# Full-array products of a chunk run in two blocks instead of ten visits

**Profiler page.** The page is one execution under the profiler, slowest core; times in us unless marked ns, Lnnn a source line. Parts: engine busy times, 40 slices in busy tenths (PEclk is TensorE's granted clock), DMA queues, the critical chain, the costliest instruction groups (busy, mean ns, idle before and its releaser), DMA issues.

```text
span 1712.6 us, 56243 instructions; the slowest of 8 cores (1692.0 to 1712.6 us)
## 1 busy us (share of the span) xinstructions
PE 1558.5 (91%) x23442; PEld 798.2 (47%) x23442; DVE 1302.1 (76%) x2717; ACT 1076.3 (63%) x2046; POOL 427.8 (25%) x512
## 2 busy tenths in 40 slices
PE   3799999999899999999999999999999999987399
PEld 1534454445454544444445445445444445442166
DVE  4699878888687787788887787897887886963243
ACT  2347776776576775677776677777776775855010
POOL 3413222232332232231231333142123232210000
PEclk9879999999999999999999999999998999998689
DMA  4231223232323233122143242242222233214220
GB/s 112 87 96 48 58 76 115 63 96 91 113 74 114 58 85 110 54 80 73 50 126 97 74 132 75 62 125 69 69 75 67 77 117 89 79 63 91 53 60 5
DMA packets 111488, 139.50 MB, mean 81 GB/s; under 512 B 41570, under 2 KB 72922, under 8 KB 111105
## 3 DMA queue, kind: packets, MB, share of 16 engines
q1 hardware_dynamic: 108641, 135.31, 27.2%
q10 hardware_dynamic: 2592, 0.59, 0.2%
HBM read 102.00 MB, written 33.05 MB: 79 GB/s over the span
## 4 chain that ended last, share of the span: by engine, by line
PE 70%; DVE 8%; DMA 8%; SPq 7%; ACT 5%; issue 3%; POOL 0%; ACTq 0%; DVEq 0%
PE score L999 16%; PE two L990 16%; PE wsum L1010 15%; PE aux L935 5%; PE aux L958 5%; DVE mxs L1537 4%; PE aux L979 4%; PE score L1191 3%; ACT Pt L1279 3%; DMA K<-qkp 2%; DMA Q<-cT 2%; PE aux L945 1%; SPq L566 1%; SPq L658 1%; SPq L568 1%
## 5 line engine op out<-in xcount | busy, mean ns | idle before, releaser
L1537 DVE TENSOR_REDUCE mxs<-two 128x1 f32<-128x512 f32 x1536 | 1022.9, 683 | 250.9 <-PE two L990 241.2
L1279 ACT ACTIVATE Pt<-score 128x512 f32<-128x512 f32 x1536 | 893.4, 598 | 416.9 <-PE score L999 401.4
L999 PE MATMUL score<-Q,K 111*32 111x512 bf16 x6144 | 625.8, 389 | 58.7 <-DMA Q<-cT 20.5
L990 PE MATMUL two<-K,Q 108*32 108x512 bf16 x6144 | 616.1, 390 | 18.3 <-DVE mxs L1537 16.8
L1010 PE MATMUL wsum<-Pt,Vh 128*32 128x256 f32 x6144 | 464.3, 384 | 0.3 <-ACT Pt L1279 0.3
L999 PEld LDWEIGHTS score<-Q,K 111*32 111x32 bf16 x6144 | 173.0, 96 | 320.9 <-ACT Pt L1279 174.3
L1010 PEld LDWEIGHTS wsum<-Pt,Vh 128*32 128x32 f32 x6144 | 199.5, 112 | 144.5 <-issue 12.1
L990 PEld LDWEIGHTS two<-K,Q 108*32 108x32 bf16 x6144 | 177.1, 97 | 173.2 <-DVE mxs L1537 75.1
L1816 POOL CAST parts<-resid 128x512 bf16<-128x512 f32 (+1 forms) x63 | 31.8, 505 | 415.7 <-DVE resid L1530 415.7
L935 PE MATMUL aux<-x_split,w_split 128*128 128x512 f32 (+1 forms) x322 | 115.5, 459 | 1.2 <-POOL x_split L1759 1.2
L1800 POOL TENSOR_TENSOR OPc<-OPc,Rb 120x396 f32<-120x396 f32 (+2 forms) x66 | 65.6, 1028 | 156.5 <-DMA tq<-t_pad 156.5
(11 more groups left out here) (183 smaller groups left out, 1071.2 us busy)
## 6 DMA issues: line engine op xcount, KB each, us to landing
qkp<-parts SPq DMA_DIRECT2D x48, 384.0 KB, 3.1
Q<-qkp SPq DMA_DIRECT2D x96, 108.0 KB
K<-qkp SPq DMA_DIRECT2D x96, 108.0 KB
o_pad<-On SPq DMA_DIRECT2D x384, 20.6 KB
blocks<-t_pad SPq DMA_DIRECT2D x112, 65.8 KB, 2.3
blocks<-t_pad SPq DMA_DIRECT2D x56, 131.5 KB, 2.8
Q<-qkp SPq DMA_DIRECT2D x96, 72.0 KB
K<-qkp SPq DMA_DIRECT2D x96, 72.0 KB
```

The source lines that it names most:

```text
L990: last = mm(maxima_bank(e)[32 * j:32 * j + 32, :], Q6[0:PROD, b, i * P + 32 * j:i * P + 32 * j + 32], K6[0:PROD, b, half * BANK:(half + 1) ...
L999: last = mm(score[half][32 * j:32 * j + 32, :], K6[:, b, i * P + 32 * j:i * P + 32 * j + 32], Q6[:, b, half * BANK:(half + 1) * BANK], sta ...
L1279: act.activation(Pt[:, i % 4, half * BANK:(half + 1) * BANK], score[half][:, :], ACT.Exp, scale=SCALE).then_inc(exp_done, 1)
L1537: dve.tensor_reduce(mxs[:, n % 2, half, i:i + 1], maxima_bank(e), AX_X, ALU.max).then_inc(max_done, 1)
```

**Old kernel.**

| what | value |
|---|---|
| time, median of three | 1716.11 us |
| the profiled execution | 1714.36 us, span of its slowest core 1712.6 us |
| busy: TensorE / VectorE / ScalarE / GpSimd | 1558.5 / 1302.1 / 1076.3 / 427.8 us |
| row maxima (L1537, VectorE), 1536 of them | mean 683 ns, idle before them 250.9 us |
| exponentials (L1279, ScalarE), 1536 of them | mean 598 ns, idle before them 416.9 us |
| Q/K products (L935) into aux, 322 | 115.5 us |
| V products (L958) into aux, 644 | 92.2 us |

**Computes.**

```python
t = gn(x)                                # group norm, 4 images, 32 channels, 64 x 64
for wr, br, wqkv, we, be in layers:      # three layers
    cols = unfold(t)                     # 288 x 4096: 3x3 taps
    cols_n = layernorm_cols(cols, ln_g, ln_b)
    xr = einsum('bdn,ed->ben', cols_n, wr) + br        # 288 -> 144
    q, k, v = split(xr.T @ wqkv.T, 3)                  # 8 heads of 18, 4 spans of 1024 tokens
    attn = softmax(einsum('bhsnd,bhsmd->bhsnm', q, k) * 18 ** -0.5)
    o = einsum('bhsnm,bhsmd->bhsnd', attn, v)
    t = fold(einsum('ben,fe->bfn', o, we) + be + cols)
x = x + gn(x) + elu(conv3x3(t, conv_w, conv_b))
x = x + L1(gn(x))                        # a convolution whose weights depend on the pixel
```

**Modification.** All fourteen Q/K products of a chunk stand at q = 14 (before: two or three at each of 9, 10, 11, 14, 15, 16), and all twenty-eight V products at q = 24 (before: seven at each of 21, 22, 24, 25). The scaling of the first Q/K tile moves from q = 13 to 15, its rounding from 14 to 16, its residue and the parts made of it from 15 to 18, its store from 20 to 22. The first of the two value evictions moves from 23 to 25.

```diff
@@ sync
-                    if q in (20, 24, 27):
-                        store_part(g, (20, 24, 27).index(q))
+                    if q in (22, 24, 27):
+                        store_part(g, (22, 24, 27).index(q))
@@ tensor
-                    if q in (9, 10, 11, 14, 15, 16):
-                        m = (9, 10, 11, 14, 15, 16).index(q)
-                        qkv(g, m // 3, m % 3, folds_before(slot))
+                    if q == 14:
+                        for t in range(2):
+                            for third in range(3):
+                                qkv(g, t, third, folds_before(slot))
                     if q == 18:
                         qkv_rest(g)
                         turn_rstd(g)
-                    if q in (21, 22, 24, 25):
-                        j = (24, 25, 21, 22).index(q)
-                        if j == 2:
-                            pe.wait_ge(ct_ready, turns_before(slot))
-                        v_tokens(g, j)
+                    if q == 24:
+                        pe.wait_ge(ct_ready, turns_before(slot))
+                        for j in (2, 3, 0, 1):
+                            v_tokens(g, j)
@@ scalar
-                    if q in (14, 18, 21):
-                        high_part(g, (14, 18, 21).index(q))
+                    if q in (16, 18, 21):
+                        high_part(g, (16, 18, 21).index(q))
-                    if q in (23, 26):
-                        take_v(g, (26 - q) // 3)
+                    if q in (25, 26):
+                        take_v(g, 26 - q)
@@ vector
-                        if half == (q != 17) and q in (13, 17, 20):
-                            scale(g, (13, 17, 20).index(q))
-                        if half and q in (15, 19, 22):
-                            residue(g, (15, 19, 22).index(q))
+                        if half == (q != 17) and q in (15, 17, 20):
+                            scale(g, (15, 17, 20).index(q))
+                        if half and q in (18, 19, 22):
+                            residue(g, (18, 19, 22).index(q))
@@ gpsimd
-                    if q in (15, 19, 22):
-                        t = (15, 19, 22).index(q)
+                    if q in (18, 19, 22):
+                        t = (18, 19, 22).index(q)
```

**After the run.** The edit cost 1.1% of the run time.

The changed kernel takes 1740.77 us (median of five runs) beside 1717.93 us for the kernel before in the same rounds; the ratio, from which runs with a disturbed die are left out, is 1.0111, with a 95% interval of 1.0075 to 1.0147. The change made the kernel slower by about 1.1%.

A forecast was written before the change was run, and what follows sets the result against it. It took TensorE as nearly full where the change acts, VectorE and ScalarE close behind. Of 2.1 x 21 = 44 us saved, about 85% is given back, leaving some 6 us: 1,710 us, range 1,680 to 1,742.

The forecast's parts named there:

- What the blocks save TensorE: Q/K and V products in the main loop: merged visits save 1.5 and 0.6 us a chunk, 44 us over 21 chunks.
- partly free already: The three Q/K visits leaving the inverse deviations, 10 us in which VectorE was always busy, were said to be partly free.
- The share given back: Main loop: about 85% of the 44 us of TensorE time saved was expected to be lost again, leaving some 6 us.
- idle time in each of the two blocks: During each block of wide products, VectorE was put at 2 us idle and ScalarE at 3 us.
- The way to the other side: Both engines' idle time in 42 blocks costs 1.6 us each instead of 0.9, giving 1,739 us; slower had chance 0.38.

**Why the prediction was wrong.**

The forecast was 1,710 us, likelier faster than slower; the kernel takes 1740.77 us. The range, 1,680 to 1,742 us, held it at its very edge, and that was luck: the cause had no place in the forecast.

**What the blocks save TensorE was right.** The forecast was 3.5 us for the fourteen Q/K products in one run, about 1.5 us less than in six visits, and 0.6 us less for V: 2.1 us a chunk. In an undisturbed chunk of the changed kernel (TensorE's timeline):

```profile
603.52 0.40 PE L999 MATMUL score<-Q,K 111*32 111x512 bf16 x4
603.86 3.53 PE L935 MATMUL aux<-x_split,w_split 128*128 128x512 f32 x14
607.32 0.40 PE L990 MATMUL two<-K,Q 108*32 108x512 bf16 x4
...
622.88 0.39 PE L999 MATMUL score<-Q,K 111*32 111x512 bf16 x4
623.21 3.35 PE L958 MATMUL aux<-w_split,x_split 128*128 128x144 f32 x28
626.49 0.40 PE L990 MATMUL two<-K,Q 108*32 108x512 bf16 x4
```

From narrow group to narrow group, less 0.22 us for the narrow one, Q/K takes 3.58 us and V 3.39, some 2.2 us less than the visits in all. A visit of three took 1.01 us before, so a product costs (3.58 - 1.01) / 11 = 0.23 us, and a visit some 0.3 us more, which goes with the change of shape. The Trainium skill says in "TensorEngine Tiling (Array Packing)", section "Key Properties", that changing the tiling mode drains TensorE; an extra cost of 0.3 us for each visit agrees with that.

**The step that failed: the three Q/K visits that leave q = 9 to 11 "were partly free already", because VectorE is full there; the wait for K behind them stood in the sum at nothing.** Three slots on, at q = 14, lies the start of a step, where TensorE needs the rows of Q and K that are loaded for two steps ahead. In seven of the 21 chunks these loads are issued right behind the thirteen transfers of a fold load, and TensorE waits for them, for K above all. There the visits did useful work in time that otherwise is idle; moved to q = 14 they come after the wait. The waits for K grew from 13.8 to 28.9 us a core. Behind the long ones the granted clock fell to 0.50, and a block of 3.53 us took up to 5.26. Together the seven steps of eight slots in which this happens took 25.3 us more, against 25.4 us for the whole loop. Moving the very same block one slot, ahead of that wait, took the kernel from a ratio of 1.0111 to one of 0.9946 to the kernel before: this is the main cause, shown by undoing it alone. Three short visits behind the wait, with no block at all, still lost 0.60%. The waits for K and for the row offsets c were in the trace of before (17.1 and 20.5 us on its slowest core), and the forecast named neither. Nor did VectorE make the visit at q = 9 free: its two products were priced at 0.75 us, and the slots 2 to 10 of a chunk, from which they are gone, became 0.75 us shorter.

**The share given back was too small.** The forecast let 85% of 44 us be given back. Away from the load waits it was more than all: a chunk gains 0.75 us in slots 2 to 10, and loses 0.47 in 10 to 18, to which two products moved from there, and 0.68 in 18 to 26, so 0.4 us net loss where 2.1 us of TensorE time had been saved. What the traces show for it is VectorE, whose idle time in each of the two blocks the forecast had put at 2 us. VectorE's timeline in that chunk:

```profile
607.77 0.69 DVE L1537 TENSOR_REDUCE mxs<-two 128x1 f32<-128x512 f32 x1 [3.22 <-PE two L990]
...
626.94 0.69 DVE L1537 TENSOR_REDUCE mxs<-two 128x1 f32<-128x512 f32 x1 [2.11 <-PE two L990]
```

It stood still for 3.22 us at the Q/K block and 2.11 at V, with the scaling and residue of both tiles to do after the first. TensorE then waits for maxima, 34.3 us a core instead of 16.8. The block does this, and not the moved scaling: with the Q/K block and the V visits as before, slots 18 to 26 took 16.41 us, and with three short Q/K visits and the same moved scaling 15.81, as before the change. Over 21 chunks the net loss of 0.4 us is some 8 us, the smaller part of the outcome. The V block without the rest made the kernel 0.9973 times as long (0.9943 to 1.0003): a gain not clear of nothing, and in its trace 0.17 us a chunk arrived of the 0.7 saved.

**The way to the other side had the right time for the wrong reason.** It priced 1,739 us from engines that run dry in the blocks; that this is so near the measured time is luck. With both blocks kept and only the first moved ahead of the wait, that idle time remained (VectorE's pauses of over 1.5 us before a maximum made 134 us a core, 154 in the changed kernel and 31 before; waits for maxima 38.6 us) and the kernel was faster than before. So engines that run dry in the blocks can't be the main reason that it became slower.

What the runs leave open is why K lands later, too. At the step of core 5 around 1030 us it came 7.9 us after the first load of Q and K was issued before (1021.84 to 1029.70) and 9.9 us in the changed kernel (1031.59 to 1041.46); the mean over all waits for K in these seven steps is 8.8 and 9.4 us. The traces show one candidate. The next step's loads of Q and K wait only for the scores of the step that ends and for the queue, and TensorE now makes these scores sooner: the loads began 3.0 us before K landed instead of 1.7 (means). Whether they hold K up was not tried.

**What to carry to other kernels.**

Before work is moved on a full engine, look at the next wait behind its old place and ask on which side of it the new one lies: work that runs while a load is on its way is free as far as it fits into the wait, and the same work after the wait is paid in full, here also at a lower clock. A saving counted in engine time is then worth what the waits around it let through, and merged visits belong ahead of such a wait.

**What was not expected of the hardware.**

The order of issue didn't free TensorE: with the fold loads put behind the loads of Q and K, the waits for K nearly vanished (13.8 to 1.0 us a core), and a transfer of 6 KB from another engine's queue waited in their stead (19.4 to 37.5 us). And a wait of 4.93 us cost about 1.5 us again in the block behind it (5.01 us instead of 3.53), which began at a granted clock of 0.50.
